# A second group's levels in the experts' PSUM banks, and four buffers of x

### Which function is being tuned?

```python
h = _layernorm(x) * (1 + ca) + sa
# attention: q = silu(h wq), k = sigmoid(h wk), v = h wv, f = 1 - k, signed decays
#   S = S * f_signed + k v^T ; o = q S        (a scan over the 256 tokens)
#   out = layernorm(o * sigmoid(h wg1 wg2)) * norm_w @ wo
x = x + ga * attn(h)
h = _layernorm(x) * (1 + cb) + sb
# experts: softmax(h Wg), top 2 of 8, y = relu(h W1 + b1) W2 + b2, weighted by the two scores
x = x + gb * ffn(h)
```

### What does the change do?

Group 1 alone gets other PSUM banks: its levels and cross product go to MU and MD, and what follows them to MT, the banks of the experts, which are idle until the first tile. The first tile now waits until group 1 has left them. x has four buffers; the first four groups are loaded before the rounds, and later ones as soon as the group four before has finished. To make room, several temporaries share storage, and the zeroing of the scattered rows goes in 8 parts instead of 4. ORDER is changed up to the end of group 5: group 2 is prepared during the levels of group 1 instead of behind them, and group 3 likewise during those of group 2; the first tile comes after the attention of group 2; the first gathers come later. From the routing of group 5 on (`rank.5`) the order is as before.

```diff
-    ZERO_PARTS = 4
+    XS = 4
+    ZERO_PARTS = 8
...
-        LEVEL_PS = {i: (L0, L1)[i % 2][:, 0:HALF] for i in range(1, LEVELS + 1)}
-        CROSS_PS = L0[:, 0:HALF]
+        LEVEL_BANKS = [(MU, MD) if g == 1 else (L0, L1) for g in range(NG)]
+        AFTER_BANK = [MT if g == 1 else A0 for g in range(NG)]
+        def sharing(banks, n):
+            return max([g + 1 for g in range(n) if banks[g] == banks[n]], default=0)
+        def level_bank(n, i):
+            return LEVEL_BANKS[n][i % 2]
...
-        x_sb, res = sb("x_sb", [P, 2, NT, D]), sb("res", [P, 2, NT, D])
+        x_sb, res = sb("x_sb", [P, XS, NT, D]), sb("res", [P, 2, NT, D])
...
             sp.dma_start(x_sb[:, 1], xg[1]).then_inc(x_loaded[1], 16)
+            for g in range(2, XS):
+                sp.dma_start(x_sb[:, g], xg[g]).then_inc(x_loaded[g], 16)
...
                 if step == "xload":
-                    sp.wait_ge(x2_ready, n - 1)
-                    sp.dma_start(x_sb[:, n % 2], xg[n]).then_inc(x_loaded[n % 2], 16)
+                    sp.wait_ge(x2_ready, n - XS + 1)
+                    sp.dma_start(x_sb[:, n % XS], xg[n]).then_inc(x_loaded[n % XS], 16)
...
                 elif step == "level0":
-                    wait(pe, cross_copied, n)
+                    wait(pe, cross_copied, sharing(LEVEL_BANKS, n))
+                    if n == 1:
+                        pe.wait_ge(setup_dve, DVE_SETUP["mod_raw"])
...
                     if i == 1:
-                        wait(pe, level_copied[7], n)
+                        wait(pe, level_copied[7], sharing(LEVEL_BANKS, n))
...
                 elif step == "mix":
-                    wait(pe, placed, n)
+                    wait(pe, placed, sharing(AFTER_BANK, n))
...
                 elif step == "tr":
                     if n == 0:
-                        pe.wait_ge(setup_dve, DVE_SETUP["won_c"])
+                        pe.wait_ge(placed, 2)
...
                 elif step == "up":
                     if n == 0:
-                        pe.wait_ge(setup_dve, DVE_SETUP["mod_raw"])
+                        pe.wait_ge(cross_copied, 2)
...
                 elif step == "down":
+                    if n == 0:
+                        pe.wait_ge(level_copied[7], 2)
```

More of the change, by code:

```diff
@@ L26 @@
 level.0.3 keys.1 carry.0.3 copy.0.3 queries.1 kf.1 level.0.4 qsig.1 vg.1.0 carry.0.4 copy.0.4 vgc.1.0 level.0.5 qraw.1
[L27 to L75, removed]
@@ L76 @@
-carry.7.7 scatter.6.1 copy7.7 tr.28 vgc.7.1 down.26 xT.28 cross.7 scatter.6.2 evict.26 wload.30 up.28 ct.7 store.26
-mix.7 relu.28 scatter.6.3 tr.29 og.7 down.27 xT.29 stats2.7 gather.2.2 up.29 evict.27 wload.31 tr.30 relu.29 down.28
+decays.1 vg.1.1 vgc.1.1 carry.0.5 copy.0.5 level.0.6 stats1.2 copy6.0 carry.0.6 rstd.2.0 level.0.7 copy7.0 carry.0.7
+norm1.2 cross.0 level0.1 ct.0 mix.0 copy0.1 level.1.1 og.0 stats2.0 turn1.2 turn2.0 hT.2 carry.1.1 rstd.0.1 onT.0
+keys.2 copy.1.1 wog.0 level.1.2 kf.2 queries.2 carry.1.2 out.0 copy.1.2 qsig.2 level.1.3 qraw.2 x2.0 vg.2.0 stats3.0
@@ new lines @@
+vg.2.1 xload.4 vgc.2.0 vgc.2.1 carry.1.3 rstd.0.2 copy.1.3 level.1.4 decays.2 carry.1.4 h2.0 level.1.5 copy.1.4
+turn3.0 carry.1.5 h2T.0 copy.1.5 level.1.6 stats1.3 logits.0 copy6.1 carry.1.6 rstd.3.0 choose.0 level.1.7 copy7.1
+carry.1.7 score.0 rank.0 norm1.3 cross.1 level0.2 ct.1 place.0 table.0 mix.1 level.2.1 og.1 turn1.3 scatter.0.0
+numbers.0 stats2.1 hT.3 turn2.1 onT.1 copy0.2 keys.3 rstd.1.1 carry.2.1 queries.3 kf.3 copy.2.1 level.2.2 wog.1 qsig.3
+scatter.0.1 vg.3.0 carry.2.2 out.1 copy.2.2 vgc.3.0 qraw.3 level.2.3 scatter.0.2 x2.1 vg.3.1 stats3.1 xload.5 vgc.3.1
@@ new lines @@
+scatter.0.3 carry.2.3 rstd.1.2 copy.2.3 level.2.4 decays.3 load.0 carry.2.4 load.1 load.2 h2.1 load.3 level.2.5
+copy.2.4 turn3.1 carry.2.5 h2T.1 copy.2.5 level.2.6 stats1.4 logits.1 copy6.2 carry.2.6 rstd.4.0 choose.1 level.2.7
+copy7.2 carry.2.7 score.1 rank.1 norm1.4 cross.2 ct.2 place.1 turn1.4 mix.2 hT.4 level0.3 og.2 stats2.2 level.3.1
+turn2.2 copy0.3 rstd.2.1 keys.4 onT.2 carry.3.1 queries.4 kf.4 copy.3.1 wog.2 level.3.2 qsig.4 out.2 carry.3.2 vg.4.0
+copy.3.2 x2.2 level.3.3 vgc.4.0 tr.0 stats3.2 xload.6 xT.0 load.4 up.0 tr.1 relu.0 load.5 carry.3.3 rstd.2.2 xT.1
@@ new lines @@
+copy.3.3 down.0 qraw.4 decays.4 level.3.4 evict.0 wload.4 vg.4.1 store.0 carry.3.4 up.1 vgc.4.1 h2.2 level.3.5 relu.1
+copy.3.4 tr.2 turn3.2 carry.3.5 xT.2 load.6 down.1 h2T.2 copy.3.5 stats1.5 level.3.6 evict.1 wload.5 rstd.5.0 logits.2
+copy6.3 carry.3.6 store.1 up.2 choose.2 level.3.7 relu.2 tr.3 load.7 carry.3.7 rank.2 copy7.3 norm1.5 score.2 cross.3
+xT.3 down.2 ct.3 place.2 table.1 mix.3 evict.2 wload.6 store.2 level0.4 og.3 scatter.1.0 numbers.1 level.4.1 stats2.3
+turn2.3 copy0.4 turn1.5 onT.3 rstd.3.1 up.3 carry.4.1 hT.5 tr.4 copy.4.1 level.4.2 relu.3 wog.3 keys.5 scatter.1.1
@@ new lines @@
+carry.4.2 xT.4 out.3 copy.4.2 kf.5 level.4.3 x2.3 scatter.1.2 queries.5 stats3.3 xload.7 vg.5.0 qsig.5 scatter.1.3
+up.4 vgc.5.0 tr.5 carry.4.3 relu.4 down.3 copy.4.3 rstd.3.2 qraw.5 xT.5 level.4.4 evict.3 wload.7 decays.5 scatter.2.0
+vg.5.1 store.3 up.5 vgc.5.1 carry.4.4 tr.6 scatter.2.1 relu.5 down.4 h2.3 xT.6 copy.4.4 level.4.5 evict.4 stats1.6
+scatter.2.2 store.4 turn3.3 up.6 carry.4.5 h2T.3 copy.4.5 tr.7 relu.6 level.4.6 rstd.6.0 logits.3 xT.7 carry.4.6
+copy6.4 scatter.2.3 down.5 norm1.6 choose.3 level.4.7 evict.5 turn1.6 copy7.4 store.5 up.7 hT.6 carry.4.7 rank.3
@@ new lines @@
+score.3 cross.4 relu.7 place.3 keys.6 load.8 ct.4 load.9 queries.6 load.10 kf.6 load.11 mix.4 qsig.6 qraw.6 level0.5
+og.4 level.5.1 stats2.4 turn2.4 tr.8 copy0.5 onT.4 down.6 rstd.4.1 load.12 carry.5.1 xT.8 copy.5.1 up.8 wog.4 evict.6
+decays.6 store.6 level.5.2 relu.8 out.4 tr.9 carry.5.2 down.7 xT.9 load.13 x2.4 level.5.3 evict.7 stats3.4 store.7
+up.9 tr.10 relu.9 down.8 load.14 copy.5.2 rstd.4.2 xT.10 vg.6.0 carry.5.3 evict.8 wload.12 copy.5.3 up.10 gather.0.0
+vgc.6.0 stats1.7 store.8 level.5.4 relu.10 h2.4 tr.11 rstd.7.0 down.9 xT.11 load.15 carry.5.4 copy.5.4 gather.0.1
@@ new lines @@
+turn3.4 norm1.7 evict.9 wload.13 level.5.5 h2T.4 store.9 up.11 carry.5.5 gather.0.2 logits.4 copy.5.5 relu.11
+level.5.6 choose.4 gather.0.3 tr.12 copy6.5 down.10 load.16 xT.12 carry.5.6 score.4 rank.4 evict.10 wload.14 level.5.7
+place.4 vg.6.1 store.10 copy7.5 carry.5.7 table.2 up.12 vgc.6.1 cross.5 part.0 tr.13 down.11 load.17 ct.5 both.0
+scatter.3.0 numbers.2 relu.12 mix.5 final.0 xT.13 evict.11 level0.6 scatter.3.1 og.5 stats2.5 level.6.1 turn2.5
+copy0.6 scatter.3.2 up.13 onT.5 wload.15 carry.6.1 tr.14 relu.13 down.12 copy.6.1 store.11 load.18 rstd.5.1 xT.14
@@ new lines @@
+outstore.0 level.6.2 evict.12 wload.16 up.14 wog.5 carry.6.2 store.12 scatter.3.3 tr.15 copy.6.2 relu.14 out.5 load.19
+level.6.3 xT.15 x2.5 scatter.4.0 down.13 stats3.5 up.15 evict.13 wload.17 scatter.4.1 tr.16 relu.15 down.14 store.13
+carry.6.3 xT.16 copy.6.3 level.6.4 evict.14 wload.18 rstd.5.2 up.16 carry.6.4 store.14 scatter.4.2 tr.17 h2.5 relu.16
+level.6.5 copy.6.4 down.15 xT.17 carry.6.5 scatter.4.3 copy.6.5 turn3.5 evict.15 wload.19 level.6.6 h2T.5 store.15
+up.17 copy6.6 carry.6.6 logits.5 relu.17 level.6.7 choose.5 tr.18 copy7.6 down.16 load.20 xT.18 load.21 load.22
@@ new lines @@
+carry.6.7 score.5 rank.5 evict.16 cross.6 place.5 store.16 up.18 ct.6 mix.6 relu.18 turn1.7 og.6 tr.19 hT.7 down.17
+stats2.6 load.23 xT.19 turn2.6 rstd.6.1 evict.17 up.19 onT.6 store.17 keys.7 relu.19 wog.6 tr.20 down.18 kf.7 load.24
+xT.20 out.6 evict.18 store.18 queries.7 x2.6 up.20 qsig.7 stats3.6 tr.21 relu.20 down.19 load.25 xT.21 vg.7.0 evict.19
+qraw.7 rstd.6.2 store.19 up.21 decays.7 vgc.7.0 level0.7 relu.21 tr.22 down.20 xT.22 load.26 h2.6 gather.1.0 copy0.7
+level.7.1 evict.20 wload.24 turn3.6 carry.7.1 store.20 gather.1.1 up.22 h2T.6 copy.7.1 tr.23 relu.22 logits.6 load.27
@@ new lines @@
+gather.1.2 down.21 xT.23 choose.6 level.7.2 evict.21 wload.25 gather.1.3 score.6 rank.6 carry.7.2 store.21 up.23
+place.6 tr.24 gather.2.0 table.3 relu.23 down.22 load.28 xT.24 level.7.3 evict.22 wload.26 gather.2.1 copy.7.2 up.24
+part.1 store.22 carry.7.3 numbers.3 tr.25 down.23 relu.24 copy.7.3 scatter.5.0 both.1 xT.25 level.7.4 final.1 evict.23
+up.25 scatter.5.1 carry.7.4 tr.26 relu.25 down.24 copy.7.4 wload.27 xT.26 scatter.5.2 level.7.5 evict.24 store.23
+wload.28 up.26 carry.7.5 store.24 tr.27 copy.7.5 scatter.5.3 relu.26 level.7.6 load.29 load.30 down.25 load.31 xT.27
@@ L78 @@
+carry.7.6 copy6.7 outstore.1 scatter.6.0 up.27 evict.25 wload.29 level.7.7 relu.27 store.25 vg.7.1 carry.7.7
+scatter.6.1 copy7.7 tr.28 vgc.7.1 down.26 xT.28 cross.7 scatter.6.2 evict.26 wload.30 up.28 ct.7 store.26 mix.7
+relu.28 scatter.6.3 tr.29 og.7 down.27 xT.29 stats2.7 gather.2.2 up.29 evict.27 wload.31 tr.30 relu.29 down.28
 store.27 rstd.7.1 xT.30 load.32 turn2.7 evict.28 load.33 up.30 onT.7 wog.7 store.28 load.34 tr.31 gather.2.3 relu.30
@@ L186, in adaln_block_kernel @@
         var_eps, rstd = sb("var_eps", [P, 3, NT]), sb("rstd", [P, 3, NT])
```

(82 more changed lines are left out.)

### Where does the old version spend its time?

One profiled execution on the slowest core, in us unless ns is written; L12 is line 12 of the kernel. 1 busy time (PEld: TensorE's weight loads), 2 busy tenths in 40 slices (PEclk: granted clock), 3 DMA queues, 4 the chain that ended last, 5 costly groups with the idle time before them and its releaser, 6 DMA issues.

```text
span 373.0 us, 6924 instructions
## 1 busy us (share of the span) xinstructions
PE 295.9 (79%) x2101; PEld 266.2 (71%) x2101; DVE 205.1 (55%) x812; ACT 152.2 (41%) x472; POOL 173.6 (47%) x214
## 2 busy tenths in 40 slices
PE   4678759967999978998899599997986978798400
PEld 1365758666899877678789499997986977788400
DVE  2586397678389777657978445685224432020222
ACT  1323101401635730344364337654663665475411
POOL 4410031372023188781108861377776577417771
PEclk9978585865899998599899969999998999899955
DMA  5399200012225013144421924184954799748531
GB/s 142 119 397 385 118 28 0 17 63 81 84 67 170 18 56 93 46 109 137 112 80 35 330 99 122 57 224 132 318 171 128 192 302 293 191 130 267 127 77 42
DMA packets 52259, 51.84 MB, mean 139 GB/s; under 512 B 5552, under 2 KB 39936, under 8 KB 51712
## 3 DMA queue, kind: packets, MB, share of 16 engines
q1 hardware_dynamic: 47984, 42.63, 36.8%
q0 software_dynamic: 4096, 8.40, 7.9%
q10 hardware_dynamic: 144, 0.39, 0.4%
HBM read 35.44 MB, written 15.96 MB: 138 GB/s over the span
## 4 chain that ended last, share of the span: by engine, by line
PE 30%; POOL 21%; issue 17%; DVE 12%; DMA 11%; SPq 4%; ACT 3%; POOLq 0%; ACTq 0%; DVEq 0%
POOL rows_in L409 9%; PE L L757 8%; POOL back L419 8%; PE MD L757 7%; PE MU L757 5%; DMA back<-rows_out,row_idx 4%; PE F L757 4%; PE A L757 3%; DMA rows_out<-ysb 3%; DMA x_sb<-in_L_attn_x_dram 3%; POOL rstd L387 3%; DVE stat L550 2%; DVE qk L608 2%; SPq L328 2%; PE MT L882 1%
## 5 line engine op out<-in xcount | busy, mean ns | idle before, releaser
L409 POOL DMA_INDIRECT rows_in<-h,row_idx x64 | 66.2, 1035 | 57.6 <-DVE row_idx L731 39.7
L757 PE MATMUL L<-qk 128*128 128x64 f32 (+3 forms) x480 | 73.3, 306 | 19.0 <-DVE qk L608 16.8
L757 PEld LDWEIGHTS L<-qk 128*128 128x128 f32 (+2 forms) x480 | 67.5, 220 | 26.7 <-DVE qk L608 20.0
L419 POOL DMA_INDIRECT back<-rows_out,row_idx x64 | 62.3, 973 | 36.2 <-issue 32.6
L385 POOL TENSOR_TENSOR var_eps<-mean_var,eps 128x4 f32<-128x4 f32 x24 | 6.3, 263 | 94.2 <-DVE mean_var L555 94.1
L608 DVE TENSOR_TENSOR qk<-qk,decay 128x512 f32<-128x512 f32 x48 | 33.9, 706 | 22.4 <-PE L L757 22.2
L495 ACT ACTIVATE hid<-MU,wbuf 128x128 f32<-128x128 f32 x118 | 33.9, 368 | 29.2 <-PE MU L757 29.0
L757 PE MATMUL MD<-wbuf,hid 128*128 128x128 f32 x236 | 38.5, 287 | 4.7 <-ACT ysb L501 4.7
L741 DVE SCALAR_TENSOR_TENSOR both<-back,score,part 128x128 f32<-128x128 f32 x32 | 9.1, 346 | 58.3 <-ACT part L506 58.3
L757 PE MATMUL MU<-xT,wbuf 128*128 128x128 f32 x236 | 34.3, 288 | 7.0 <-issue 4.7
L757 PEld LDWEIGHTS MD<-wbuf,hid 128*128 128x128 f32 x236 | 32.9, 202 | 5.9 <-issue 5.9
(11 more groups left out here) (140 smaller groups left out, 520.6 us busy)
## 6 DMA issues: line engine op xcount, KB each, us to landing
wbuf<-in_L_ffn_packed_dram SPq DMA_DIRECT2D x59, 257.5 KB, 3.5
xs<-rows_in SPq DMA_DIRECT2D x47, 128.0 KB, 2.7
rows_out<-ysb SPq DMA_DIRECT2D x47, 128.0 KB
rows_in<-zeros SPq DMA_DIRECT2D x8, 384.0 KB, 12.2
w_own<-in_L_ffn_packed_dram SPq DMA_DIRECT2D x1, 2060.0 KB, 17.0
x_sb<-in_L_attn_x_dram SPq DMA_DIRECT2D x8, 256.0 KB, 3.2
out_dram<-res SPq DMA_DIRECT2D x8, 256.0 KB, 2.7
ga_t<-mod_rows_dram SPq DMA_DIRECT2D x1, 1024.0 KB, 4.6
```

The source lines that it names most:

```text
L409: pool.indirect_dma_start(out=rows_in[chunk % 2], out_offset=bass.IndirectOffsetOnAxis(ap=row_idx[:, n, i, k:k + 1], axis=0), in_=h2[:, n ...
L419: pool.indirect_dma_start(out=back[:, n % 2, i, k], out_offset=None, in_=rows_out[chunk], in_offset=bass.IndirectOffsetOnAxis(ap=row_idx[: ...
L757: return pe.matmul(o, lhsT, rhs, start=start, stop=stop)
```

### How fast was the old version?

| What | Before |
| --- | --- |
| time, median of 3 runs | 373.88 us |
| time of the profiled execution | 375.06 us |
| its span on the core | 373.0 us |
| TensorE busy | 295.9 us (79%) |
| VectorE busy | 205.1 us (55%) |
| ScalarE busy | 152.2 us (41%) |
| GpSimd busy | 173.6 us (47%) |

### Did it help?

Run time went down by 4.5%.

| What | Before | After |
| --- | --- | --- |
| time, median | 373.85 us (372.57 to 374.17, 4 runs) | 356.69 us (355.03 to 358.67, 4 runs) |
| ratio to before, 95% interval | | 0.9549 (0.9496 to 0.9603) |
| span of the profiled execution | 373.0 us | 356.9 us |
| TensorE busy | 295.9 us | 284.8 us |

What follows compares the result with a forecast made beforehand. Order bounds the start: levels alternate between TensorE and VectorE, and the next group's wait behind mixing and late preparation. 3 + 5 + 10 = 18 us, about two thirds kept: 12 us, so 362 us, range 353 to 371.

Steps and rivals of the forecast that it cites:

- With banks of its own, group 1 can start behind the cross products: 3 us less.: Start of group 1's levels: with separate banks level 0 comes at about 41 instead of 44.53, 3 us less.
- Group 2's levels can start 4 to 6 us earlier still.: Group 2's preparation comes during group 1's levels, so its levels start behind group 1's cross products: a further 4 to 6 us.
- the first three groups: Where the prediction said the change acts: no engine is full there, and the order of steps bounds the start.
- Both waits for x should go: 10 us.: Later in the chain: waits for x of 4.6 and 5.2 us should go with four buffers filled two groups ahead.
- Expert work moves into rounds where TensorE is already full: Cost, not priced singly: the first tile waits for group 1's places, moving expert work into rounds with TensorE full at full clock.
- The gathers, left unpriced: The order puts the first gathers behind group 4's normalisation; the prediction gave this no size.
- its full price of 18 us: Sum of the gains before any cut: 3 for banks, 5 for group 2's levels, 10 for the waits for x.
- The third that I cut off: About two thirds of the 18 us kept, giving 12 us, against later tiles and the unchanged order from the sixth group on.

### Why was the prediction right in its number and wrong in most of its sum?

The forecast was 362 us with a range of 353 to 371 us; the kernel took 356.7 us. The direction and the range held; the gain was 17 us instead of 12. The terms it was summed from did not come in as priced.

- **The main cause.** The gain comes from the order: the preparation of groups 2 to 6 (statistics, transposes, keys, queries, values) begins a round earlier, among the levels of the groups ahead, and the experts' tiles start later. With the attention's steps alone put back to the old order, and banks, four buffers of x and the tiles' places kept, the kernel took 372.4 us against 356.7 us; with the experts' tiles, scatters and gathers alone put back (and group 1 in the old banks), 365.5 us against 359.0 us. These orders were put together and not tuned, so the losses may be overstated: one of the kind went from 375.0 to 367.8 us when a single group's preparation was spread out. In the changed kernel TensorE has work between the levels, where it takes turns with VectorE: up to the end of group 5 it ran the same 1219 matmuls, 4.4 us less idle and 11.9 us less busy, at a mean granted clock of 0.89 instead of 0.84. Why the clock rose was not separated from the idle time. The clock alone did not make the gain: with the old order of the attention it was 0.87 up to the same point, but TensorE was idle 40.5 us instead of 34.3 us, and 372.4 us were left.
- **"With banks of its own, group 1 can start behind the cross products: 3 us less."** This step failed. Its first level began 1.9 us earlier (44.53 to 42.66 us), and the banks are not what let it start. In the new order it stands ahead of group 0's mixing. It came 4.5 us behind the cross products before, still 4.5 us with the new banks in the old order, 1.8 us with the old banks in the new order, and 1.0 us with both. The cross products themselves came 1.6 us later, 1.2 us of which were lost ahead of the statistics of group 2 that VectorE now does there; and the round of group 0 ended 1.5 us later than before. With group 1 put back in the old banks the kernel took 359.0 us, 2.3 us more, with overlapping intervals.
- **"Group 2's levels can start 4 to 6 us earlier still."** The mechanism was right, the place mostly wrong. Group 2's levels began 1.0 us behind group 1's cross products instead of 4.6 us, and 2.8 us earlier in all. Early preparation of groups 2 and 3 alone was worth 4.5 us (367.8 us against 372.4 us with none, intervals just overlapping), about what I gave for group 2 alone. The forecast took the first three groups for the place where the change acts; early preparation of groups 4 to 6, which it had not priced, was worth 8.8 us (363.6 us). Of the 16.3 us gained by the end of group 5, 12.0 came in the rounds of groups 4 and 5.
- **"Both waits for x should go: 10 us."** They went, but with the order of before four buffers, the shared temporaries and the finer zeroing together brought 3.4 us (ratio 0.991, 0.987 to 0.995). I added the lengths of two transfers on the chain as if nothing stood behind them; VectorE had waited only 7.3 us, and in that stretch it now waited 4.3 us for TensorE and 3.9 us for the layer norm's deviations from GpSimd. With three buffers instead of four the changed kernel took 357.6 us: in the new order the loads have room anyway.
- **"Expert work moves into rounds where TensorE is already full", as a cost.** As a cost it held only where a group is prepared late: 372.4 us with the tiles later against 369.2 us (the first of the two has the new banks too, and the intervals overlap). With early preparation it turned round: 359.0 us with the tiles later, 365.5 us without. TensorE was full in those rounds because the tiles stood there: between 100 and 120 us it was busy 19.7 us before, 17.3 us with the tiles later and the old preparation, and 18.5 us in the changed kernel. So moving the tiles on freed time; that the early preparation is what uses it fits the times above, but was not followed in the traces.
- **The gathers, left unpriced.** Moved by themselves, with early preparation, they changed 365.5 to 364.7 us, which is not measurable.

That the sum came so close is luck: at its full price of 18 us it lies within 1 us of the measured 17 us, but the 10 us for x were mostly not there, the banks' 3 us were not shown, and about as much came from the rounds of groups 4 to 6, which it left out. The third that I cut off stood for later tiles as a cost; they turned out to be part of the gain.

### What carries over to other kernels?

Where two engines alternate in a chain, independent work for the next round belongs between the links, not behind the chain; and the work that fills those gaps at present has to be moved on at the same time, since here either move alone gained or lost only some 3 us. A wait on the chain that ended last is an upper bound: ask what stands behind it (here TensorE and GpSimd) before adding its full length. For the worth of a reordering, compare two traces at a moment at which both have run the same instructions, and split the difference into idle time and busy time.
